# WKV mixing run beside the feed-forward chunks, and an even stream of maxima in attention, in a four-stage macaron kernel

## The chip, the cores and the metric

One core of one Trainium2 chip runs the whole kernel. The metric is the device time of one launch in microseconds (us), the median of the runs shown; a profiled execution of the same program gives the trace.

## What is computed

Activations are 2 x 1024 tokens of 128 features. Two layers follow each other, each a half-weighted feed-forward, a mixer, and the same feed-forward again:

```
x = x + 0.5 * ffn0(layernorm(x))       # F0A
x = x + wkv(layernorm(x))              # A0
x = x + 0.5 * ffn0(layernorm(x))       # F0B, the same weights
x = x + 0.5 * ffn1(layernorm(x))       # F1A
x = x + attention(layernorm(x))        # A1
x = x + 0.5 * ffn1(layernorm(x))       # F1B, the same weights
```

ffn0 is a top-2 mixture of 8 experts with hidden size 256 and two shared experts, with exact Gelu; ffn1 routes to 4 of 16 experts by groups, with Silu. The WKV mixer takes a blend of each token with the one before it, projects it to k, v and r, and forms, per feature,

```
k = exp(min(xm @ Wk.T, 60));  kv = k * (xm @ Wv.T)
wkv = decayed running sum of kv (the newest token has a weight of its own);  wk = the same of k, + 1e-9
out = (sigmoid(xm @ Wr.T) * wkv / wk) @ Wo.T
```

Attention has 8 heads of 32 features over 1024 keys, with an exact softmax.

## The kernel before

The program writes every engine's instruction queue by hand, with semaphores between the engines; each engine works through its queue in order. The 2048 tokens are four chunks of 512 (`NCH`, `CH`). A matmul in fp32r is split in three (`split3`, lines 775 to 777: high by high, low by high, high by low).

**A feed-forward chunk** is `main` on each engine. ffn0 has 20 units of 128 hidden features, four of them shared. Per unit u TensorE (PE) does the up product into one of three PSUM banks, the down product of unit u-4 (lines 867, 868, 870), and for every second unit a matmul that spreads the gate (line 859). ScalarE (ACT) applies Gelu (`hidden`, line 1291) and rounds the gated unit of before (line 1300); VectorE (DVE) multiplies by the gate (`gated`, line 1762); GpSimd (POOL) forms the low half of the gated unit (line 691). At the end `take` and `finish` turn the sum back to tokens (lines 1305, 881) and `add_half` (line 1768) adds it to x. `beside_unit` places the routing of the next chunk (`GATES0`) and the reading of the one after it (`READ0`: statistics, norm, transposes, split, router) behind given units. PSUM bank `T_BANK` serves transposes, gates and `finish`; bank `R_BANK` serves the router.

**The mixer A0** begins beside F0A's last chunk: `MIX_BESIDE` puts statistics, norm, transposes and the blend (`mix`) of its chunks 0 to 2 there. The rest is a stage of its own between F0A and F0B, with an order written out on each engine: on DVE `mix_sums` (cap, product with v, two scans at line 1843, the newest token's weight at lines 1846 and 1847), `mix_invert` (lines 1852, 1853), `mix_divide`, `mix_add`, with F0B's first reads and routing between them. ACT does `mix_exp` for Exp and `mix_gate` for a sigmoid by Tanh; POOL multiplies by it (`gate_average`); PE does the three products of a chunk (`mix_products`) and `mix_out` (line 977). The split of ffn1's weights (`split_f1`) stands beside F0A's third chunk.

**Attention** has 64 units of (head group, 512 queries, 128 keys); eight units are a phase. In a unit PE does four score matmuls (line 1120), the weighted sums of the unit before (line 1134, eight matmuls of 32 columns), and *halves*: matmuls (line 1083) that give the scores over which DVE takes the next phase's maxima (line 1941). A phase needs 32 halves; `HALF_RATE` places 5, 5, 5, 5, 5, 4, 3, 0 in its units, each into one of three banks. After the last of them `max_out` (DVE), `max_rows` (PE, line 1088) and two DMAs of ACT put the maxima into the query rows before the next phase starts. ACT takes the exponentials (line 1467); POOL adds those of two units (a pair) for each of four heads (line 757); `prob_sums` (PE, line 1144) sums these over keys, in the middle of each odd unit, for the pair before. DVE also inverts the sums of the phase before, in six parts (line 1962). Projections of the second batch entry (`STEP_RATE`) and the out products of the first (`OUT_UNITS`) stand in some phases.

Of the kernel before, what the change touches and what calls it, by code (L numbers as in the profile page):

```python
# [110 lines left out]
def macaron_kernel(nc, x_in, time_decay, time_first, time_mix, Wk, Wv, Wr, Wo, router_w, router_b, w1, b1, w2, b2,  # L111
                   sw1, sb1, sw2, sb2, Wq, Wkv_down, Wk_up, Wv_up, Wo1, gate_w, expert_up, expert_down,
                   shared_up, shared_down, out):
    with ExitStack() as ctx:
# [39 lines left out]
        class MixStage:  # L154


            def __init__(self, name, before):
# [7 lines left out]
                self.kvr = sem(name + "_kvr")  # L165
                self.ke = sem(name + "_ke")
# [175 lines left out]
        def chunk(n):  # L342
            return bass.ds(n * CH, CH)
# [39 lines left out]
        def hslot(S, u, gated):  # L383
# [3 lines left out]

        block = ctx.enter_context(nc.Block())
# [6 lines left out]
        GATES0 = dict(rank=4, order=5, pair=6, e2=6, comb=8, parts=9, ct=12, ce=12)  # L395
        READ0 = dict(stats=10, rs=10, norm=12, tr=15, xh=15, xl=15, router=17, lg=17, lt=19, sg=19, pw=18)
# [3 lines left out]
        MIX_BESIDE = {4: ("stats0",), 5: ("stats1",), 6: ("norm0",), 7: ("norm1",), 10: ("tr0", "xt0"), 11: ("mix0",),  # L400
                      13: ("tr1", "xt1"), 14: ("mix1",), 15: ("stats2",), 17: ("norm2",), 19: ("tr2", "xt2"), 20: ("mix2",)}
        MIX_BESIDE_POOL = {4: ("rs0",), 5: ("rs1",), 15: ("rs2",)}
# [5 lines left out]
        KVR = ((0, 1, 2), (3, 4, 5))  # L408
        MIX_IN = (R_BANK, R_BANK, R_BANK, T_BANK)
        MIX_OUT = (R_BANK, R_BANK, 4, T_BANK)  # L410
# [12 lines left out]
        BESIDE_LAST = {-2: ("stats0",), -1: ("stats1",), 6: ("norm0",), 7: ("norm1", "tr0", "xh0", "xl0"),  # L423
# [9 lines left out]
        def beside_unit(S, u, steps, nxt, far):  # L433

            order = ((GATES0, nxt), (READ0, far)) if S.ffn.gelu else ((GATES1, nxt), (READ1, far))
            for places, at in order:
                for step, place in places.items():

                    if S is F1B and places is GATES1 and at and at[1] == 1:
                        continue  # L440
                    if at and place == u and step in steps and (at[0] is S or at[1] == 0 or step in READ1):
                        steps[step](*at)
# [17 lines left out]
        HALF_RATE = (5, 5, 5, 5, 5, 4, 3, 0)  # L460
# [4 lines left out]
        def items_of(at):  # L465

            p, r = divmod(at, KT)
            items = []
            if p + 1 < PHASES:
                first = sum(HALF_RATE[:r])  # L470
                items += [("half", p + 1, first + k) for k in range(HALF_RATE[r])]
                if r == KT - 1:
                    items.append(("rows", p + 1, 0))
# [109 lines left out]
        def _(pool):  # L583
# [135 lines left out]
            def beside_mix(u):  # L719
                if u == 0:  # L720
                    first_states()
                run_named(MIX_BESIDE_POOL.get(u, ()), {"rs": lambda S, n: pow_ln(S, n, n % 2)}, A0)

            ffn(F0A, beside=beside_mix)
            pow_ln(A0, 3, 1)

# [7 lines left out]
            gate_average(0)  # L734
            gate_average(1)
            pow_ln(F0B, 0, 0)
            gate_average(2)
            pow_ln(F0B, 1, 1)
            gate_average(3)
            pow_route(F0B, 0)  # L740
            ffn(F0B, then=F1A)
# [29 lines left out]
        def _(pe):  # L771
# [52 lines left out]
            def gates_in(S, n):  # L824
                if S is F0B and not (isinstance(n, int) and n == 0):
                    pe.wait_ge(A0.xu, NCH)
# [6 lines left out]
            def tr_far(S, n):  # L833
                if S.ffn.gelu:
# [115 lines left out]
            def mix_in(S, n):  # L950
                if n in (1, 2):
                    pe.wait_ge(A0.xm, n)
                tr_in(A0, n, n % 2, MIX_IN[n])

            def mix_products(n):
                pe.wait_ge(A0.xm, n + 1)
                if n >= 2:
                    pe.wait_ge(A0.nd, n - 1)
                    pe.wait_ge(A0.sg, 2 * n - 3)
                for w in range(3):  # L960
                    c = slice(w * P, (w + 1) * P)
                    last = split3(ps[:, KVR[n % 2][w], :], a0w[:, 0, c], a0w[:, 1, c], xh[:, chunk(n)], xl[:, chunk(n)])
                last.then_inc(A0.kvr, 1)

            def mix_out(n):
                _, num, _ = mix_parts(n)
                pe.wait_ge(A0.rw, n + 1)
                if n == 0:
                    pe.wait_ge(A0.xm, 3)
                elif n == 1:  # L970
                    pe.wait_ge(A0.xu, 1)
                elif n == 2:
                    pe.wait_ge(A0.nd, 4)
                else:
                    pe.wait_ge(F0B.ce, 1)
                for t in range(TT):
                    last = mm(ps[:, MIX_OUT[n], t * P:(t + 1) * P], num[:, t * P:(t + 1) * P], a0o[:, :], start=True, stop=True)
                last.then_inc(A0.yd, 1)

            start(F0A)  # L980
            ffn(F0A, beside=lambda u: run_named(MIX_BESIDE.get(u, ()), {"tr": mix_in}, A0))
            mix_products(0)
            mix_products(1)
            mix_in(A0, 3)
            mix_products(2)
            mix_out(0)
            mix_products(3)
# [1076 lines left out]
```

## Time and profile before

| | us |
|---|---|
| median of 3 runs (824.52 to 825.33) | 825.31 |
| the profiled execution | 824.93 |
| its span, first to last instruction | 823.1 |
| busy in it: PE, DVE, ACT, POOL | 738.2, 569.1, 518.2, 523.9 |
| mean granted TensorE clock (share of full speed) | 0.950 |

The trace lists, for each instruction, its start and length, and which engine ended the idle time in front of it. Matmuls overlap: their spacing is the better measure, their listed width is more than that.

### The profile page before, as it was taken

What the parts mean: (1) busy time and instruction counts of PE and PEld (TensorE: products, weight loads), DVE (VectorE), ACT (ScalarE), POOL (GpSimd) and SP (SyncE); (2) the same over time, 40 slices, a digit from 0 to 9 for tenths busy, and PEclk for the clock granted to TensorE, in tenths of its full rate; (3) what the DMA queues carried; (4) which work ended last, traced back from release to release, by engine and by line L of the source; (5) the groups of instructions that cost most, each with busy time, mean ns of one, the idle gap of its engine ahead of it and who ended that gap; (6) DMA issues with size and microseconds to landing.
All of it is one profiled execution on the core that took longest, in us unless ns stands there. A gap on an engine that the chain in (4) does not pass through costs nothing.

```text
span 823.1 us, 11385 instructions
## 1 busy us (share of the span) xinstructions
PE 738.2 (90%) x3447; PEld 462.5 (56%) x3447; DVE 569.1 (69%) x1523; ACT 518.2 (63%) x908; POOL 523.9 (64%) x457
## 2 busy tenths in 40 slices
PE   3899999754699999998888799999999999999897
PEld 2677776533477777765656354444434434337665
DVE  5556466889973563766677976877678788575763
ACT  3888887421388888776655066565665555776665
POOL 4888798611297887875676045664766566647666
PEclk9999999875699999999999679999999999999999
DMA  9100011000000000000002650042024002000000
GB/s 237 43 0 0 1 84 45 1 0 0 1 1 1 0 1 0 1 2 0 1 0 52 131 126 2 0 94 62 2 50 105 2 16 114 2 2 1 13 14 26
DMA packets 20090, 25.36 MB, mean 31 GB/s; under 512 B 5788, under 2 KB 14408, under 8 KB 19784
## 3 DMA queue, kind: packets, MB, share of 16 engines
q1 hardware_dynamic: 18744, 24.60, 11.8%
q8 instruction: 25, 0.41, 0.2%
q10 hardware_dynamic: 1264, 0.14, 0.1%
q14 instruction: 25, 0.20, 0.1%
q0 software_dynamic: 32, 0.00, 0.0%
HBM read 8.35 MB, written 3.67 MB: 15 GB/s over the span
## 4 chain that ended last, share of the span: by engine, by line
PE 63%; DVE 22%; ACT 5%; issue 3%; POOL 3%; SPq 2%; DMA 1%; DVEq 0%; POOLq 0%; ACTq 0%
PE ps L1120 8%; PE ps L1134 7%; PE ps L1083 6%; PE ps L775 6%; PE ps L776 5%; PE ps L777 5%; PE ps L870 5%; PE ps L867 5%; PE ps L868 5%; PE ps L1144 4%; DVE hb L1762 3%; DVE mc L1941 2%; PE ps L859 2%; DVE mc L1936 2%; DVE xn L1593 2%
## 5 line engine op out<-in xcount | busy, mean ns | idle before, releaser
L691 POOL TENSOR_TENSOR qst<-hb,qst 128x512 fp32r<-128x512 f32 x144 | 187.1, 1305 | 68.5 <-ACT qst L1300 66.0
L1467 ACT ACTIVATE hb<-ps 128x512 f32<-128x512 f32 x256 | 142.1, 598 | 89.0 <-PE ps L1120 72.2
L1762 DVE TENSOR_TENSOR hb<-hb,ps 128x512 f32<-128x512 f32 x192 | 130.2, 685 | 78.8 <-PE ps L859 44.3
L1300 ACT ACTIVATE qst<-hb 128x512 fp32r<-128x512 f32 x240 | 150.9, 629 | 52.4 <-DVE hb L1762 51.4
L1941 DVE TENSOR_REDUCE mc<-ps 128x1 f32<-128x512 f32 x224 | 140.1, 678 | 40.3 <-PE ps L1083 40.2
L691 POOL TENSOR_TENSOR kst<-hb,qst 128x512 fp32r<-128x512 f32 x96 | 124.5, 1306 | 36.0 <-ACT qst L1300 35.5
L757 POOL TENSOR_TENSOR acc<-hb 128x512 f32<-128x512 f32 x63 | 80.0, 1289 | 88.4 <-ACT hb L1467 88.4
L1291 ACT ACTIVATE hb<-ps,b1T 128x512 f32<-128x512 f32 x160 | 109.6, 687 | 23.2 <-PE ps L777 22.5
L1120 PE MATMUL ps<-qst,kst 98*128 98x512 f32 x256 | 109.7, 444 | 1.8 <-ACT hb L1467 1.4
L868 PE MATMUL ps<-qst,kst 128*128 128x512 f32 x240 | 95.4, 398 | 0.0
L1120 PEld LDWEIGHTS ps<-qst,kst 98*128 98x128 f32 x256 | 47.7, 191 | 84.7 <-ACT hb L1467 58.0
L1083 PE MATMUL ps<-kst,qst 96*128 96x512 f32 x224 | 87.9, 421 | 0.9 <-DVE mc L1941 0.9
L775 PE MATMUL ps<-xh,qk 128*128 128x512 f32 (+1 forms) x160 | 78.1, 488 | 4.2 <-issue 3.7
L757 POOL TENSOR_TENSOR hb<-hb 128x512 f32<-128x512 f32 x40 | 50.5, 1282 | 32.0 <-ACT hb L1467 32.0
L1134 PE MATMUL ps<-hb,v_sb 128*32 128x512 f32 x512 | 68.2, 604 | 0.0
L867 PE MATMUL ps<-qst,kst 128*128 128x512 f32 x160 | 64.3, 402 | 0.1
L776 PE MATMUL ps<-xh,qk 128*128 128x512 f32 (+1 forms) x160 | 63.6, 398 | 0.0
L777 PE MATMUL ps<-xl,qk 128*128 128x512 f32 (+1 forms) x160 | 63.6, 398 | 0.0
L1291 ACT ACTIVATE hb<-ps 128x512 f32<-128x512 f32 x80 | 47.5, 595 | 21.5 <-PE ps L777 21.0
L1768 DVE SCALAR_TENSOR_TENSOR x<-ps,x 128x512 f32<-128x512 f32 (+1 forms) x16 | 11.1, 692 | 61.9 <-PE ps L881 61.9
L1083 PEld LDWEIGHTS ps<-kst,qst 96*128 96x128 f32 x224 | 43.3, 193 | 18.7 <-DVE mc L1941 13.2
L868 PEld LDWEIGHTS ps<-qst,kst 128*128 128x128 f32 x240 | 46.4, 193 | 10.4
(292 smaller groups left out, 1395.5 us busy)
## 6 DMA issues: line engine op xcount, KB each, us to landing
qst<-qk SPq DMA_DIRECT2D x48, 128.0 KB, 2.4
kst<-qk SPq DMA_DIRECT2D x48, 128.0 KB, 2.4
ffn_split<-qst SPq DMA_DIRECT2D x1, 1920.0 KB, 6.0
qst<-ffn_split SPq DMA_DIRECT2D x1, 1920.0 KB, 7.3
x<-in_L_attn_x_dram SPq DMA_DIRECT2D x2, 512.0 KB, 6.1
hb<-in_L_ffn_w_dram SPq DMA_DIRECT2D x1, 1024.0 KB, 8.5
out_dram<-x SPq DMA_DIRECT2D x4, 256.0 KB, 2.3
ffn_split<-kst SPq DMA_DIRECT2D x1, 640.0 KB, 9.1
```

Source lines behind the costliest of these rows:

```text
L691: nc.gpsimd.tensor_tensor(hidden_lo[u % SLOTS], hslot(S, u, True), hidden_hi[u % SLOTS].bitcast(F32), ALU.subtract).then_inc(hid_lo, 1)
L757: nc.gpsimd.tensor_tensor(pair_sum(pair, j), first[:, j, :], second[:, j, :], ALU.add).then_inc(A1.sm, 1)
L775: mm(out_ap, hi, rh, start=start, stop=False)
L868: mm(ps[:, Y_BANK, :], lo[:, c], hidden_hi[u % SLOTS], start=False, stop=False)
L1083: mm(ps[:, BANK_OF["half", p, i], :], qst[g][0:KROWS, qc, j, k * P:(k + 1) * P], kst[g][0:KROWS, j, half * CH:(half + 1) * CH], start=True ...
L1120: mm(ps[:, at % SC_BANKS, :], kst[g][0:ROWS, j, kt * P:(kt + 1) * P], qst[g][0:ROWS, qc, j, :], start=True, stop=True).then_inc(A1.sc, 1)
L1134: last = mm(ps[HD * j:HD * j + HD, 4, :], vv[:, b * KT + kt, c:c + HD], probs_of(at)[:, j, :], start=(kt == 0), stop=(kt == KT - 1))
L1291: A(hslot(S, u, u < f.NS), ps[:, U_BANKS[u % 3], :], f.act, bias=b1T[:, c:c + 1] if f.gelu else 0.0).then_inc(S.actd, 1)
L1300: A(hidden_hi[u % SLOTS], hslot(S, u, True), ACT.Copy).then_inc(hid_hi, 1)
L1467: A(probs_of(G * UN + n)[:, j, :], ps[:, at % SC_BANKS, :], ACT.Exp, scale=HD ** -0.5).then_inc(A1.ex, 1)
L1762: V.tensor_tensor(hslot(S, u, True), hslot(S, u, False), ps[:, G_BANKS[f.gate(u) % 2], :], ALU.mult).then_inc(S.gated, 1)
L1941: V.reduce_max(mc[:, k, i % 2:i % 2 + 1], ps[:, BANK_OF["half", p, i], :], AX.X).then_inc(A1.mxr, 1)
```

## The change

Mixing becomes a part of `main`: the eight chunks of F0A and F0B, and the first two of F1A behind them, form one list, and each engine runs through it, unrolled, with `run_beside` placing the steps of the mixer behind units of the chunk. Mixer chunk n is worked beside chunk n+1; its out product and addition stand in chunk n+2. The blend is formed in place in PSUM, the k product goes to `T_BANK`, the v and r products to `R_BANK`, one after the other. The split of ffn1's weights moves to F0A's first chunk.

```diff
+F0_ORDER = (*((F0A, n) for n in range(NCH)), *((F0B, n) for n in range(NCH)), (F1A, 0), (F1A, 1))
-GATES0 = dict(rank=4, order=5, pair=6, e2=6, comb=8, parts=9, ct=12, ce=12)
-READ0 = dict(stats=10, rs=10, norm=12, tr=15, xh=15, xl=15, router=17, lg=17, lt=19, sg=19, pw=18)
+GATES0 = dict(rank=4, order=5, pair=6, e2=6, comb=8, parts=9, ct=14, ce=14)
+READ0 = dict(stats=11, rs=11, norm=13, tr=16, xh=16, xl=16, router=18, lg=18, lt=20, sg=20)
-MIX_BESIDE = {4: ("stats0",), 5: ("stats1",), 6: ("norm0",), 7: ("norm1",), 10: ("tr0", "xt0"), 11: ("mix0",),
-              13: ("tr1", "xt1"), 14: ("mix1",), 15: ("stats2",), 17: ("norm2",), 19: ("tr2", "xt2"), 20: ("mix2",)}
+MIX_BESIDE = {4: ("out",), 5: ("add", "stats", "rs"), 7: ("norm",), 9: ("tr", "xt"), 10: ("mix",), 11: ("k",),
+              12: ("exp",), 13: ("kread", "cap"), 14: ("v", "kv"), 15: ("r", "ksum"), 16: ("tanh", "kvsum"),
+              17: ("rread", "sigmoid", "den", "num"), 18: ("eps", "invert0"), 19: ("gate", "invert1"),
+              20: ("invert2",), 21: ("invert3",), 22: ("divide",)}
+F1_SPLIT = {12: ("f1up",), 14: ("f1down", "f1uplow"), 16: ("f1downlow",)}
+def run_beside(u, p, steps):
+    if p == 0:
+        for name in F1_SPLIT.get(u, ()):
+            if name in steps:
+                steps[name]()
+    for name in MIX_BESIDE.get(u, ()):
+        n = p - 2 if name in ("out", "add") else p - 1
+        if name in steps and 0 <= n < NCH:
+            steps[name](n)
...
-BESIDE_LAST = {-2: ("stats0",), -1: ("stats1",),
+BESIDE_LAST = {-5: ("stats0",), -2: ("stats1",),
...
-HALF_RATE = (5, 5, 5, 5, 5, 4, 3, 0)
+HALF_RATE = HALVES // KT
+FIRST_HALVES = (5, 5, 5, 5, 4, 4, 4)
 def items_of(at):
     p, r = divmod(at, KT)
+    if r == KT - 1 and p + 1 < PHASES:
+        items.append(("rows", p + 1, 0))
+    p, r = divmod(at + 1, KT)
+    if p == 0:
+        first = sum(FIRST_HALVES[:at])
+        items += [("half", 1, first + k) for k in range(FIRST_HALVES[at])]
+    elif p + 1 < PHASES:
+        items += [("half", p + 1, HALF_RATE * r + k) for k in range(HALF_RATE)]
...
 # every engine, in place of ffn(F0A), the mixing stage and ffn(F0B):
+for p in range(2 * NCH):
+    main(*F0_ORDER[p], F0_ORDER[p + 1], F0_ORDER[p + 2], lambda u: run_beside(u, p, STEPS_MIX))
...
 # PE
+def mix_keys(n):
+    pe.wait_ge(A0.xm, n + 1)
+    mix_product(n, 0, T_BANK)
+def mix_values(n):
+    S, m = F0_ORDER[n + 3]
+    pe.wait_ge(S.xn, m + 1)
+    mix_product(n, 1, R_BANK)
+def mix_receptance(n):
+    pe.wait_ge(A0.kv, n + 1)
+    mix_product(n, 2, R_BANK)
+STEPS_MIX = {"tr": mix_in, "k": mix_keys, "kread": lambda n: pe.wait_ge(A0.ke, n + 1), "v": mix_values,
+             "r": mix_receptance, "rread": lambda n: pe.wait_ge(A0.sg, 2 * n + 1), "out": mix_out}
...
 def attend(G):
-            if j == 1 and at % 2 and at > 1:
-                prob_sums(at // 2 - 1)
         if at:
             weighted_sums(at - 1)
+        if at % 2 == 0 and at:
+            prob_sums(at // 2 - 1)
...
 # DVE
+def mix_stats(n):
+    if n:
+        dve.wait_ge(A0.xu, n)
+    stats_of(A0, n, A0.chain, 1, T_BANK)
 def mix(n):
-    xm = xn[:, h, :, :].rearrange("p t d -> p (t d)")
+    xm = ps[:, T_BANK, :]
...
+"norm": lambda n: normalise_beside(A0, n, A0.chain, 1, T_BANK)
...
+def mix_invert(n, part):
+    den, _, _ = mix_parts(n)
+    c = slice(part * P, (part + 1) * P)
+    last = V.reciprocal(den[:, c], den[:, c])
```

## Rows read from the trace of the kernel before

**Rows 1.** The page: the chain that ended last, by engine.

```profile
PE 63%; DVE 22%; ACT 5%; issue 3%; POOL 3%; SPq 2%; DMA 1%; DVEq 0%; POOLq 0%; ACTq 0%
```

**Rows 2.** Windows between chunk ends: length, busy time (instructions) by engine, granted clock, DMA.

```profile
core 0: us, PE busy (x) PEld busy (x) DVE busy (x) ACT busy (x) POOL busy (x), PEclk, DMA share, GB/s
...
127.16:166.73 39.57, 32.31 (x134) 23.91 (x133) 31.41 (x68) 23.37 (x39) 26.41 (x22) 0.91 0.00 1
166.73:226.00 59.27, 30.61 (x112) 22.35 (x111) 54.94 (x115) 15.65 (x26) 10.78 (x10) 0.65 0.00 0
...
258.40:291.07 32.67, 32.58 (x150) 24.76 (x150) 17.71 (x61) 26.40 (x45) 27.79 (x23) 1.00 0.00 0
...
sum 294.01, PE 256.57 PEld 192.13 DVE 195.36 ACT 201.49 POOL 204.74; mean PE 32.07 PEld 24.02 DVE 24.42 ACT 25.19 POOL 25.59
```

**Rows 3.** DVE groups from 140 to 226 us: count, busy us, mean ns.

```profile
L1853 DVE RECIPROCAL v_sb<-v_sb 128x512 f32<-128x512 f32 x4 | 13.4, 3353 | 0.1
L1843 DVE TENSOR_TENSOR_SCAN seq<-cols,seq,v_sb 128x512 f32<-128x512 f32 x8 | 10.0, 1293 | 0.1
...
L1846 DVE SCALAR_TENSOR_TENSOR v_sb<-v_sb,cols,seq 128x512 f32<-128x512 f32 x4 | 3.0, 752 | 0.1
...
L1839 DVE TENSOR_SCALAR v_sb<-v_sb 128x512 f32<-128x512 f32 x4 | 1.7, 419 | 0.0
```

**Rows 4.** One line's instructions, 127 to 226 us: ns least/median/most.

```profile
L1527 DVE TENSOR_TENSOR xl<-xn,xh x4: 693/1164/1661, 144.1 to 187.2; 128x512 fp32r<-128x512 f32 x4
```

**Rows 5.** Settled chunk: DVE in order of time, and POOL's group of powers.

```profile
270.12 0.69 DVE L1762 TENSOR_TENSOR hb<-hb,ps 128x512 f32<-128x512 f32 x1
270.72 0.87 DVE L1571 BATCH_NORM_STATS2 stats<-x 128x6 f32 x4
...
274.04 1.12 DVE L1586 SCALAR_TENSOR_TENSOR xn<-x,mv,ps 128x128 f32<-128x128 f32 x4
...
L680 POOL TENSOR_TENSOR rstd<-mv,neghalf 128x4 f32<-128x4 f32 x1 | 1.0, 1007 | 0.0
```

**Rows 6.** PE in order of time, 140 to 226 us.

```profile
145.81 0.65 PE L799 MATMUL ps<-ident,xn 128*128 128x128 f32 x4 [2.60 <-DVE xl L1527]
...
159.01 1.09 PE L799 MATMUL ps<-ident,xn 128*128 128x128 f32 x4 [3.52 <-DVE xn L1593]
...
160.32 0.63 PE L868 MATMUL ps<-qst,kst 128*128 128x512 f32 x1
...
224.60 1.16 PE L977 MATMUL ps<-a0o,v_sb 128*128 128x128 f32 x8
```

**Rows 7.** ACT in order of time: Tanh behind Exp, and the return to Gelu.

```profile
171.42 0.59 ACT L1402 ACTIVATE v_sb<-ps 128x512 f32<-128x512 f32 x1
...
221.75 1.28 ACT L1291 ACT_TABLE_LOAD   x1
223.05 1.27 ACT L1291 ACTIVATE hb<-ps,b1T 128x512 f32<-128x512 f32 x2
```

**Rows 8.** Windows of two phases of attention, columns as in rows 2.

```profile
582.88:614.04 31.16, 30.36 (x162) 12.96 (x163) 25.10 (x45) 18.78 (x36) 20.07 (x16) 1.00 0.06 12
...
712.75:738.30 25.55, 24.62 (x158) 8.95 (x160) 17.22 (x84) 18.57 (x38) 14.98 (x12) 1.00 0.00 1
```

**Rows 9.** PE in the middle of an odd unit of attention.

```profile
614.66 0.40 PE L1083 MATMUL ps<-kst,qst 96*128 96x512 f32 x1
615.00 0.63 PE L1144 MATMUL ps<-acc,ones 128*32 128x512 f32 x3
...
615.99 0.50 PE L1120 MATMUL ps<-qst,kst 98*128 98x512 f32 x1
```

**Rows 10.** PE at the end of attention, two blocks of eight in a row.

```profile
736.32 1.04 PE L1183 MATMUL ps<-hb,ones 128*32 128x512 f32 x8
737.18 1.04 PE L1134 MATMUL ps<-hb,v_sb 128*32 128x512 f32 x8
```

**Rows 11.** PE and POOL at the start of an odd unit of attention.

```profile
590.78 0.50 PE L1120 MATMUL ps<-qst,kst 98*128 98x512 f32 x1
...
591.99 2.53 POOL L757 TENSOR_TENSOR hb<-hb 128x512 f32<-128x512 f32 x2 [2.95 <-ACT hb L1467]
```

More of the change, by code:

```diff
@@ L368, in in_sbuf @@
         def in_sbuf(S, n):
-            return S.ffn.gelu and isinstance(n, int) and n == 0
+            return S is F0A and n == 0
         def routing(S, n, name):
@@ L440, in beside_unit @@
                         continue
-                    if at and place == u and step in steps and (at[0] is S or at[1] == 0 or step in READ1):
+                    if at and place == u and step in steps and (at[0].ffn is S.ffn or at[1] == 0 or step in READ1):
                         steps[step](*at)
@@ L465, in items_of @@
         def items_of(at):
+            items = []
             p, r = divmod(at, KT)
[L468 to L473, printed above, removed]
+            if r == KT - 1 and p + 1 < PHASES:
[6 more added lines that the diff above has]
+                items += [("half", p + 1, HALF_RATE * r + k) for k in range(HALF_RATE)]
             if at < len(STEP_RATE):
@@ L833, in tr_far @@
             def tr_far(S, n):
-                if S.ffn.gelu:
+                if S is F0B and n == 0:
+                    pe.wait_ge(F0A.ce, NCH)
+                elif S.ffn.gelu:
                     pe.wait_ge(S.ce, n)
@@ L947, in ffn, with mix_in @@
                 main(S, NCH - 1, (then, 0) if then else None, (then, 1) if then else None, beside)
[L950 to L955, printed above, removed]
-                pe.wait_ge(A0.xm, n + 1)
[L957 to L963, printed above, removed]
+            def mix_in(n):
+                tr_in(A0, n, 1, T_BANK)
@@ L1807, in main, with ffn @@
                     gated(*nxt, 3)
-            def ffn(S, then=None, beside=None, before_last=None):
+            def ffn(S, then=None, beside=None):
                 first = S.chain.n
@@ L1851, in mix_invert, with mix_first, mix_eps @@
+            def mix_first(n, base, k):
+                h = n % 2
+                val = tuple(mix_parts(n))[k]
+                return V.scalar_tensor_tensor(val, val, cols[:, 5:6], seq[:, base + h * CH:base + h * CH + CH], ALU.mult, ALU.add)
+            def mix_eps(n):
                 den, _, _ = mix_parts(n)
                 A0.chain(V.tensor_scalar(den, den, 1e-9, None, ALU.add))
-                A0.chain(V.reciprocal(den, den))
+            def mix_invert(n, part):
+                den, _, _ = mix_parts(n)
+                c = slice(part * P, (part + 1) * P)
+                last = V.reciprocal(den[:, c], den[:, c])
+                if part == TT - 1:
+                    A0.chain(last)
@@ L1862, in mix_add @@
                 xv = x[:, n * TT:(n + 1) * TT, :]
-                V.tensor_tensor(xv, ps[:, MIX_OUT[n], :].rearrange("p (t d) -> p t d", t=TT), xv, ALU.add).then_inc(A0.xu, 1)
-            STEPS_MIX = {"stats": lambda S, n: stats_of(S, n, S.chain, n % 2),
-                         "norm": lambda S, n: normalise(S, n, S.chain, n % 2), "mix": mix}
+                V.tensor_tensor(xv, ps[:, T_BANK, :].rearrange("p (t d) -> p t d", t=TT), xv, ALU.add).then_inc(A0.xu, 1)
+            STEPS_MIX = {"stats": mix_stats, "norm": lambda n: normalise_beside(A0, n, A0.chain, 1, T_BANK), "mix": mix,
+                         "cap": mix_cap, "kv": mix_kv, "ksum": lambda n: mix_sum(n, SK, 0), "kvsum": lambda n: mix_sum(n, SKV, 1),
+                         "den": lambda n: A0.chain(mix_first(n, SK, 0)),
+                         "num": lambda n: mix_first(n, SKV, 1).then_inc(A0.nd, 1), "eps": mix_eps,
+                         **{f"invert{k}": lambda n, k=k: mix_invert(n, k) for k in range(TT)},
+                         "divide": mix_divide, "add": mix_add, "f1uplow": split_f1_up, "f1downlow": split_f1_down}
@@ L1892, in _ @@
-            mix_divide(2)
-            rank(F0B, 0)
-            order(F0B, 0)
-            pair(F0B, 0)
-            split_lo(F0B, 1, F0B.chain)
-            mix_add(2)
-            comb(F0B, 0)
-            parts(F0B, 0)
-            mix_invert(3)
-            mix_divide(3)
-            mix_add(3)
-            gated(F0B, 0, 2)
-            gated(F0B, 0, 3)
+            for p in range(2 * NCH):
+                main(*F0_ORDER[p], F0_ORDER[p + 1], F0_ORDER[p + 2], lambda u: run_beside(u, p, STEPS_MIX))
```

204 lines of the change are left out of this document (67 added, 137 removed).

## The prediction

> **What bounds the kernel now.** I read the page first: TensorE (PE) carries 63% of the chain that ended last, VectorE (DVE) 22% [rows 1]. Then the windows cut at the ends of the eight chunks of the first two feed-forwards. The reader is to see two kinds of stretch. A settled chunk takes 32.67 us, PE is busy for 32.58 of it, and DVE is idle for 15: PE is the bound. From the end of F0A's third chunk the picture turns: the fourth chunk, with a part of the mixing beside it, takes 39.57 us, and then come 59.27 us in which DVE is busy for 54.94 and PE for 30.61, at a granted clock of 0.65 [rows 2]. The sum over seven chunks and the mixing is 294.0 us; seven settled chunks would be 228.7, so **the mixing costs 65.3 us now**, nearly all of it DVE's queue. In attention a phase of eight units without extra jobs takes 31.16 us with PE busy for 30.36, so a pair of units is 7.79 us, bound by PE; the last phase, which has no maxima, takes 25.55 [rows 8].
>
> **Part 1, mixing beside the chunks.** The own stage goes, and four chunks (the second of F0A to the first of F0B) each take one chunk of mixing.
>
> *PE.* Added per chunk: three products of three matmuls, the transposes in and the out product. 150 matmuls fill 32.58 us, 0.22 apiece with the short ones among them; I take 0.23 for a full one, so nine cost 2.1; four transposes are at most 0.65 and eight out matmuls at most 1.16 wide [rows 6], of which I take 0.4 and 1.0, as each overlaps its neighbour. Floor of such a chunk: 32.7 + 3.5 = **36.2**.
>
> *DVE.* Added per chunk: statistics 1.5 and norm 1.4 with their small copies [rows 5], the mix 2.1 (three of the 0.75 and 0.69 kind), cap and epsilon 0.4 each, the product with v 0.7, two scans 2.5, two first-token steps 1.5, the reciprocal 3.4 to 3.8 in four pieces, divide 0.7, add 0.7: about 16 [rows 3, 4]. Seven of them read only SBUF beside a GpSimd that is busy 27.8 of 32.7 us. The trace prices that: the subtraction with two SBUF inputs took 0.693 us at best and 1.661 at worst [rows 4]; I add 0.6 to each, 4 in all (ends 0 and 7). DVE then has 17.7 + 16 + 4 = 37.7 us of work: it alone would just fit over PE's floor.
>
> *ScalarE (ACT).* 26.4 us now [rows 2], plus four activations of about 0.6 to 0.7 and the table loads. One Exp now stands among the Gelus: a load of 1.28 us before it and one after [rows 7]. Tanh after Exp needed none; whether it shares Gelu's table no run shows, so two to four loads, and I take two. That is 32: not a bound by its sum, but each step waits in order.
>
> *GpSimd (POOL).* *GpSimd (POOL).* 27.8 now [rows 2], one power of 1.0 [rows 5] and one gate product of some 1.3 more: 30; the time that it is locked out in turn, up to 6, still fits under 43, and one gate product of 1.3, in all 30 of 27.8 before; its locked-out time of up to 6 still fits under 43, and would be next if a chunk came down to 38.
>
> *Where PE then stands still.* Counted from the start of the previous chunk's last addition. In the settled chunk DVE ends unit 10's gating at 270.12 + 0.69 - 258.40 = 12.4 [rows 5]. Ahead of it now come add, statistics and norm, 3.6 us, of which I let idle gaps take 1.5; mixing adds 2.1, so the mixed tokens are there at 16.6. PE is at the key product after eight steps of about 1.5, the out product, the transposes: 14.1. It **waits 2.5**, and every later up and down product is queued behind that wait. From then, ACT needs the key product and unit 12's up product (1.6), its Gelu and split (1.3), the load and the Exp (1.9): 4.8, and PE wants the bank's release at 3.7: **1.1**. The Gelu of unit 13 comes behind the load back (2.0), then DVE's gating (0.7) and the far chunk's norm (1.4), for which the value product waits since both use the reader's bank: 8.8 against PE's 6.7: **2.1**. From unit 15 on DVE carries two scans, both first-token steps, epsilon, two reciprocal pieces, five gatings and one subtraction, with their lock waits 12 us for PE's 9 or so; PE's last down product is late by **1.9**. Sum: 36.2 + 2.5 + 1.1 + 2.1 + 1.9 = **43.8 us** per mixing chunk. So four chunks cost 4 x 11.1 = 44.4 more; the weight splits of the later feed-forward, moved to the first chunk, where DVE has more to read, 1 (ends 0 and 3). SP's two copies of those splits start earlier with nothing queued near behind them: nothing. Gain: 65.3 - 45.4 = **19.9**. Ends: 36.2 per chunk gives 50, and 47 gives 7.
>
> One price speaks against this part. Each chunk now switches ACT's table away from Gelu and back, where the stage did it once for all. In the trace a Gelu began at 223.05, straight behind a load from 221.75 [rows 7], so a switch costs 1.28 here. The Trainium skill, "ScalarE: Activation LUTs", section "What ACT_TABLE_LOAD costs", adds a drain of about 1.38 us to each switch; by it the two in a chunk would cost some 2.8 more, an estimate from that page. By the row they don't, and the sum keeps 1.28.
>
> **Part 2, the maxima and the sums in attention.** Five halves a unit become four, and they start a unit earlier. The sums of probabilities leave the middle of the odd unit for the end of the even one. In the middle they take 0.34 to enter and 0.99 to run, where a matmul else follows after 0.23: 1.1, and a tenth more for the change back [rows 9]. At the stage's end such blocks stand back to back 0.86 apart [rows 10]. So PE gets back some 0.3 a pair, and with it the waits on DVE's fifth maximum, some 0.4 a pair: its own need falls to about 7.0. **What is late next** is POOL: the sums now end the even unit, so the next odd unit's first score stands behind them, and they themselves wait for four adds, of which the first can start only when the odd unit before has its first exponential. From a unit's first score to its first add took 1.21 us, an add 1.27 [rows 11]; 1.21 + 4 x 1.27 + 0.1 for the signal + 0.9 = **7.3 a pair**. Six phases gain 4 x 0.5 = 2 each, the first phase 1.5; the last, at 6.4 a pair now, is stretched to 7.3 and loses about 2; jobs that fall outside the loop take 1.5. Gain: **10** (ends 4, with the loop at 7.5, and 20, with PE's need alone). The statistics of the last feed-forward that move three units earlier cost nothing: DVE has a fifth of a phase idle [rows 8].
>
> **Sum.** 824.93 of the profiled execution - 19.9 - 10 = **795.0**; that execution is 0.4 under the median, so 795 stands for both.
>
> **Rivals.**
> *DVE by its sum alone.* If ACT's and PE's waits fall into each other's shadow, a chunk is DVE's 37.7 plus some 2 at the end: 39.6, and the time 778. For it: 15 us idle in a settled chunk [rows 2]. Against: the fourth chunk now, with three small steps in a row, stood still for 7 us though its DVE work was 31.4 [rows 2].
> *Dearer table switches.* Four loads instead of two, or a drain behind each: 2.6 a chunk on the path of Exp and the next Gelu, 10.4 in all: 805. The rows speak against the drain and are silent on Tanh. The page above is the rule for the drain.
> *Attention gives nothing:* the loop through POOL closes at today's 7.8, since DVE also reads SBUF there: 805.
> *The clock falls in the mixing chunks (slower).* After a wait of 2.60 us PE went on at full clock; after one of 3.52 us its matmuls were 0.63 us wide instead of 0.40, granted 1.2 GHz instead of 2.4 [rows 6, 9]. My longest wait is 2.5. If lock waits push the wait for the mixed tokens over 3.5 in each chunk, matmuls cost 0.2 more. From 37 such matmuls a chunk (7.5 us x 4 = 30) the whole gain is gone; with 80, half a chunk, it is 16 x 4 = 64: **859**. Against: PE is busy for over 80% of such a chunk, and the fourth chunk of before, with that wait in it, still had a granted clock of 0.91 [rows 2].
>
> **How the numbers follow.** My case 0.46; DVE alone 0.22; dearer switches 0.12; attention nothing 0.07; clock 0.07; the rest (PE's floor, about 766, or two losses together, about 815) 0.06. The range runs from 775, just under DVE's case, to 814, over both middle cases together with the lower end of the attention gain; some 0.2 lies outside or at its edges. What a measurement of this kernel can tell from no change is about 0.2%. Only the clock case lies on the slow side, so faster 0.92, same 0.01, slower 0.07.
>
> **What would show it.** Right: no stretch with DVE at 9 tenths and PE at 5 after F0A; four chunk ends some 43 to 44 us apart, the others at 33; in them PE idle before the key product behind DVE's split, before the value product behind the norm, and at the end behind POOL's split; two table loads a chunk. In attention a pair of units at 7.3 with PE idle before the sums behind POOL, and a longer last phase. Wrong: mixing chunks under 41 or over 47, half-clock matmuls inside them, four loads, or a pair of units under 7.1 or over 7.6.

## The result, and the profile after

The changed kernel takes **811.03 us** (median of four runs, 810.62 to 811.70) against 825.08: a ratio of 0.9832 with a 95% interval of 0.9818 to 0.9846, so 14 us faster where 30 were forecast. Its profiled execution took 810.97 us for a span of 809.2. The chain that ended last now has TensorE (PE) at 56% and VectorE (DVE) at 25%, against [rows 1]; PE's share fell, though the mixing stage is gone:

```profile
PE 56%; DVE 25%; ACT 10%; issue 5%; POOL 3%; DMA 1%; ACTq 1%; DVEq 0%; POOLq 0%
```

The windows of the four chunks that hold mixing and of the first without, cut as those of [rows 2] (columns: window, length, then busy time and instructions of PE, weight loads, DVE, ACT, POOL, then granted clock, DMA share, GB/s):

```profile
64.46:107.57 43.11, 36.98 (x165) 26.89 (x164) 35.10 (x91) 31.49 (x52) 29.20 (x26) 1.00 0.00 1
107.57:152.60 45.03, 38.83 (x170) 28.43 (x169) 36.06 (x92) 30.90 (x50) 30.27 (x26) 0.96 0.00 1
152.60:196.83 44.23, 38.87 (x170) 28.35 (x170) 35.83 (x92) 30.91 (x51) 30.31 (x26) 0.96 0.00 1
196.83:240.99 44.16, 37.56 (x170) 27.22 (x169) 35.82 (x92) 30.91 (x50) 30.28 (x26) 1.00 0.00 1
240.99:273.82 32.83, 32.74 (x154) 24.95 (x153) 18.18 (x62) 26.35 (x44) 28.80 (x24) 1.00 0.00 1
```

A mixing chunk takes 44.1 us on average; no engine is busy throughout. PE's waits in those four chunks (us in total, times, longest):

```profile
PE ps L780 <- DVE xl L1506: 10.7, 4, 2.7
PE ps L780 <- DVE xn L1563: 7.0, 4, 1.9
PE ps L780 <- ACT v_sb L1386: 2.7, 3, 0.9
PE ps L804 <- DVE xn L1563: 1.5, 3, 0.5
PE ps L780 <- DVE v_sb L1824: 1.2, 3, 0.4
```

The key product waits for the mixed tokens' split, the up product of a later unit for the exponential (0.9), the value product for the far chunk's norm, and the third product, by 0.4, for the product with v. Two of the four chunks show a granted clock of 0.96: they hold a stretch at 1.2 GHz, which the prediction had named as a sign of being wrong, but it costs next to nothing (44.23 us with it in the third, 44.16 without in the fourth; the first two average 44.07). Else the picture so far is the forecast one. Most of the time was lost behind it. Three pairs of units of attention in a phase without extra jobs, then its last unit and the next phase's first, the *end* of the phase:

```profile
564.24:571.50 7.26, 7.26 (x45) 3.18 (x41) 5.51 (x9) 4.88 (x10) 5.00 (x4) 1.00 0.01 2
571.50:578.76 7.26, 7.26 (x45) 3.18 (x41) 6.05 (x10) 4.45 (x8) 5.00 (x4) 1.00 0.00 0
578.76:586.01 7.25, 7.25 (x44) 3.18 (x40) 6.26 (x12) 4.45 (x8) 5.00 (x4) 1.00 0.00 0
586.01:590.65 4.64, 3.52 (x21) 1.62 (x17) 3.65 (x10) 2.40 (x5) 2.66 (x3) 1.00 0.03 7
590.65:597.14 6.49, 5.83 (x25) 1.96 (x25) 4.08 (x5) 2.77 (x5) 2.81 (x2) 0.74 0.80 173
```

Inside the phase a pair takes 7.26 us; across the end it takes 11.13. The same two units took 7.97 in the kernel before:

```profile
605.88:610.30 4.42, 3.62 (x26) 1.02 (x22) 2.90 (x8) 2.16 (x5) 1.90 (x2) 1.00 0.02 4
610.30:613.85 3.55, 3.55 (x22) 1.70 (x18) 2.78 (x5) 2.27 (x5) 3.15 (x3) 1.00 0.41 87
```

In order of time (start, us, engine, line, operation; in brackets the idle time before and what ended it), the end in the changed kernel reads:

```profile
586.48 0.17 DVE L1506 TENSOR_TENSOR m<-mneg,mr 128x16 f32<-128x16 f32 x1
586.80 0.27 PE L1079 MATMUL ps<-ident,m 128*32 128x128 f32 x1 [0.28 <-DVE m L1506]
587.10 0.27 ACT L1434 ACTIVATE mt<-ps 32x128 fp32r<-32x128 f32 x1
...
587.40 1.15 ACTq L1437 DMA_DIRECT2D qst<-mt  x2
...
588.60 1.57 ACT L1447 ACTIVATE hb<-ps 128x512 f32<-128x512 f32 x3 [1.23 <-PE ps L1111]
...
590.52 1.82 DVE L1940 TENSOR_TENSOR seq<-seq 128x512 f32<-128x512 f32 x1
590.65 0.50 PE L1111 MATMUL ps<-qst,kst 98*128 98x512 f32 x1 [0.84 <-DMA qst<-mt]
...
592.99 0.50 PE L1074 MATMUL ps<-kst,qst 96*128 96x512 f32 x1 [0.66 <-DVE mc L1910]
...
593.67 1.94 PE L1125 MATMUL ps<-hb,v_sb 128*32 128x512 f32 x8
```

The rows of maxima pass through DVE, PE, ACT and a DMA before the next phase's first score at 590.65; three exponentials stand behind the DMA's issue on ACT; DVE's division, 1.82 us here, stands ahead of the next maxima, so PE waits again at 592.99; from 593.67 eight matmuls take 1.94 us, where the same eight took 1.06 at 588.75. The window's granted clock is 0.74, a stretch at 1.2 GHz among 2.4.

Cut at each unit's first score, all of attention up to unit 63 adds up as follows (us, one profiled execution each; "ends" are the seven pairs of a phase's last unit and the next one's first, some with further jobs in them; "last" is the second to seventh unit of the phase without maxima; "inside" is all else):

| kernel | total | seven ends | last | inside |
|---|---|---|---|---|
| before | 256.1 | 59.4 | 19.7 | 177.0 |
| after | 260.9 | 68.3 | 22.6 | 170.0 |
| mixing alone | 255.9 | 59.4 | 19.7 | 176.8 |
| attention alone | 257.3 | 64.6 | 22.6 | 170.1 |
| sums in the odd unit's middle | 267.6 | 76.1 | 19.7 | 171.8 |
| sums at the odd unit's end | 259.5 | 69.9 | 21.3 | 168.4 |
| old stream, sums at the even end | 263.1 | 60.4 | 22.6 | 180.0 |
| early maxima | 262.4 | 64.7 | 22.6 | 175.1 |
| rows on SyncE | 256.6 | 64.1 | 22.6 | 169.9 |
| early maxima, odd end, rows on SyncE | 254.3 | 64.5 | 20.8 | 169.1 |

The change took 7.0 us out of the insides and put 8.9 into the ends and 2.9 into the last phase.

### The profile page after: what moved, and what is told of

Read it like the earlier page. It is cut to its first block, busy times and chain, and to the rows that moved or that the text cites. A ratio compares the mean times of both kernels' runs of the same rounds, so it can differ in the third digit from the quotient of the medians.

```text
span 809.2 us, 10819 instructions
## 1 busy us (share of the span) xinstructions
PE 727.9 (90%) x3447; PEld 456.6 (56%) x3447; DVE 577.1 (71%) x1541; ACT 524.7 (65%) x914; POOL 522.1 (65%) x457
## 4 chain that ended last, share of the span: by engine, by line
PE 56%; DVE 25%; ACT 10%; issue 5%; POOL 3%; DMA 1%; ACTq 1%; DVEq 0%; POOLq 0%
PE ps L1111 7%; PE ps L1125 6%; PE ps L1074 6%; PE ps L780 6%; PE ps L781 5%; PE ps L782 5%; DVE hb L1739 5%; PE ps L875 3%; PE ps L872 3%; PE ps L873 3%; PE ps L1135 3%; DVE mc L1910 3%; DVE mc L1905 2%; PE ps L864 2%; ACT qst L1290 2%
## 5 line engine op out<-in xcount | busy, mean ns | idle before, releaser
L1111 PE MATMUL ps<-qst,kst 98*128 98x512 f32 x256 | 107.3, 432 | 5.5 <-DMA qst<-mt 2.9
L1111 PEld LDWEIGHTS ps<-qst,kst 98*128 98x128 f32 x256 | 48.5, 192 | 64.6 <-ACT hb L1447 35.3
L780 PE MATMUL ps<-xh,qk 128*128 128x512 f32 x160 | 76.5, 478 | 6.3 <-issue 3.7
L1125 PE MATMUL ps<-hb,v_sb 128*32 128x512 f32 x512 | 69.9, 619 | 0.0
L781 PE MATMUL ps<-xh,qk 128*128 128x512 f32 x160 | 64.4, 402 | 0.0
L782 PE MATMUL ps<-xl,qk 128*128 128x512 f32 x160 | 64.2, 401 | 0.0
L1281 ACT ACTIVATE hb<-ps 128x512 f32<-128x512 f32 x80 | 47.4, 594 | 20.9 <-PE ps L782 20.4
L780 PE MATMUL ps<-xh,qst 128*128 128x512 f32 (+1 forms) x80 | 40.8, 509 | 0.0
```

The lines of the kernel that those rows point to most:

```text
L780: mm(out_ap, hi, rh, start=start, stop=False)
L1111: mm(ps[:, at % SC_BANKS, :], kst[g][0:ROWS, j, kt * P:(kt + 1) * P], qst[g][0:ROWS, qc, j, :], start=True, stop=True).then_inc(A1.sc, 1)
L1125: last = mm(ps[HD * j:HD * j + HD, 4, :], vv[:, b * KT + kt, c:c + HD], probs_of(at)[:, j, :], start=(kt == 0), stop=(kt == KT - 1))
L1281: A(hslot(S, u, u < f.NS), ps[:, U_BANKS[u % 3], :], f.act, bias=b1T[:, c:c + 1] if f.gelu else 0.0).then_inc(S.actd, 1)
```

## The experiments

Each was timed beside the kernel before on one chip; the ratios compare across chips, the microseconds less well (before: 823.6 to 824.4 there).

**One part at a time.** For the mixing alone, attention's streams are put back; for attention alone, that part is put into the kernel before:

```diff
-        HALF_RATE = HALVES // KT
+        HALF_RATE = (5, 5, 5, 5, 5, 4, 3, 0)
...
-                    if at % 2 == 0 and at:
-                        prob_sums(at // 2 - 1)
+                        if j == 1 and at % 2 and at > 1:
+                            prob_sums(at // 2 - 1)
...
-        BESIDE_LAST = {-5: ("stats0",), -2: ("stats1",),
+        BESIDE_LAST = {-2: ("stats0",), -1: ("stats1",),
```

> Only the mixing part of the change; attention is that of the kernel before (five halves a unit, the sums in the middle of the odd unit, the statistics where they were). Theory: the mixing gives what its chunk ends show, 17 at the end of F0B and 18.4 two chunks later, and attention takes the 4.5 back, so this kernel is at 806 to 808 us, ahead of the whole change. Rival: the two parts cost each other something, and mixing alone is no better than the whole, 811.

806.40 us, ratio 0.9789 (0.9766 to 0.9812): the theory's 806 to 808. By the ratio the mixing alone is worth 17.4 us.

> Only the attention part; the mixing keeps its own stage. Theory: slower than the kernel before by 4 to 6, 829 to 831 us, with the pairs inside a phase at 7.3 us and the pairs across a phase's end at 8.5 to 11. Rival (my prediction): faster by 10, 815.

825.49 us, ratio 1.0023 (1.0001 to 1.0046): 1.9 us slower, against a forecast gain of 10, but less than the theory's 4 to 6. The table says why: its insides and last phase are those of after, its ends are 3.7 shorter. The same instructions took 8.61 instead of 11.13 and 9.70 instead of 10.93 us at two ends, with no stretch at the lower clock. The two units of the first of these ends:

```profile
605.01:608.91 3.90, 3.51 (x22) 1.62 (x18) 2.91 (x8) 2.12 (x5) 1.90 (x2) 1.00 0.02 4
608.91:613.62 4.71, 4.41 (x25) 1.67 (x25) 3.68 (x7) 2.93 (x6) 3.65 (x3) 1.00 0.58 127
```

**Where the sums stand.**

```diff
-                    if at % 2 == 0 and at:
+                    if at % 2 and at > 1:
                         prob_sums(at // 2 - 1)
```

> The whole change, but the sums of probabilities stand at the end of the odd unit, behind its weighted sums, and no longer at the end of the even one. They still stand next to matmuls of their own kind, and GpSimd has a unit more to be done. Theory: the loop through GpSimd is open, so a pair inside a phase falls from 7.26 to PE's need of 7.0 (18 pairs, 4.5 us), the last phase gets back the 2.9 that it lost, and the pairs across an end, where the exponentials stand behind the rows' copy and DMA issue, get back some 0.3 to 0.7 each: 800 to 803 us. Rival: PE's own need and the rows' DMA set the pairs, GpSimd only follows: 809 to 811, and only the last phase is shorter.

813.19 us, 0.9878 (0.9858 to 0.9898): no better than after. The theory fell. A pair inside is 7.23 us with PE busy for all of it, so PE's own need is 7.23, not 7.0; and each of the last four ends has a wait of 2.2 us before the rows' transpose, where after has one of 0.3. Windows of the phase's last inner pair and of the unit behind it, GpSimd (POOL), DVE and PE in that unit, and PE's waits for the rows in attention:

```profile
577.27:584.50 7.23, 7.23 (x45) 3.29 (x41) 6.06 (x12) 4.45 (x9) 5.07 (x4) 1.00 0.00 0
584.50:591.70 7.20, 4.37 (x29) 1.88 (x25) 6.06 (x13) 2.73 (x6) 2.97 (x3) 1.00 0.02 5
```

```profile
585.71 1.26 POOL L762 TENSOR_TENSOR acc<-hb 128x512 f32<-128x512 f32 x1 [1.61 <-ACT hb L1447]
585.77 1.23 DVE L1920 COPY m<-mr 128x16 f32<-128x16 f32 x1
586.91 0.16 DVE L1506 TENSOR_TENSOR m<-mneg,mr 128x16 f32<-128x16 f32 x1
587.23 0.27 PE L1079 MATMUL ps<-ident,m 128*32 128x128 f32 x1 [2.23 <-DVE m L1506]
```

```profile
PE ps L1079 <- DVE m L1506: 9.2, 5, 2.2
```

In the changed kernel the sums at the end of the even unit before covered the negation of the maxima; moved away, PE reaches the rows' transpose 0.9 us earlier. The other 1.06 us of the longer wait are the copy above: it took 0.17 us in after and 1.23 here, beside GpSimd's add.

> The whole change, but the sums of probabilities go back to the middle of the odd unit; the maxima stay four a unit and a unit early. Theory: no loop through GpSimd, PE pays the change of kind of matmul again (0.3 a pair): 7.5 us inside a phase, the last phase back at 25.6, the ends shorter by 0.3 to 0.7 each: 808 to 811 us, and the pairs across an end still some 0.5 longer than before, since the halves and the rows now stand in the same unit. Rival: the whole loss is the sums' place, and this is at 803 to 805, with the ends as before.

Its edit puts the sums back as in the first diff, the stream of maxima stays. 817.43 us, 0.9928 (0.9908 to 0.9949): slower than either expected. The last phase is 19.7 again, so its 2.9 were the price of the sums' place; the same 9.2 us of waits for the rows stand at the ends, which take 76.1.

```diff
-        HALF_RATE = HALVES // KT
+        HALF_RATE = (5, 5, 5, 5, 5, 4, 3, 0)
...
```

> The whole change, but the maxima keep the old stream (five a unit, then 4, 3 and none in a phase's last unit); only the sums stand at the end of the even unit. Against the mixing alone (806.4) this shows the sums' place by itself. Theory: a pair with ten maxima falls from 8.03 to 7.7, TensorE's own need, 5 to 6 in all; the last phase pays 2.9 to the loop through GpSimd, the moved statistics up to 2, and the ends stay at the 8 of before, since no maxima and rows meet in one unit: 803 to 806 us, so the uniform stream is what costs the rest of the 811. Rival: the loop through GpSimd holds up every pair and every end, 810 to 812.

811.64 us, 0.9847 (0.9829 to 0.9865): the rival's number, by another way. The ends stay at 60.4, though PE now waits for the rows' landing at them (5.4 us with 0.9 at the start of attention), which the sums in the middle of a phase's last unit had covered before:

```profile
PE ps L1107 <- DMA qst<-mt: 5.4, 7, 1.1
```

A pair with ten maxima falls only from 8.04 to 7.95; the unit with the moved statistics takes 7.83 where its like take 4.41 (with a stretch at 1.2 GHz in it; 6.21 in attention alone without one), the last phase 2.9 more. Under the old stream, moving the sums brings nearly nothing and costs the last phase.

**The chain at a phase's end.** The maxima are spread so that a phase's last unit but one has a single one:

```diff
-        HALF_RATE = HALVES // KT
-        FIRST_HALVES = (5, 5, 5, 5, 4, 4, 4)
+        HALF_RATE = (4, 5, 4, 5, 4, 5, 4, 1)
+        FIRST_HALVES = (5, 5, 5, 5, 5, 5, 2)
...
```

> The whole change, but a phase's maxima are spread 4, 5, 4, 5, 4, 5, 4, 1 over its eight units in place of 4 in each, so that the last unit but one has a single one and VectorE's negated maxima, and with them the rows' transpose, copy and DMA, are ready some 2.5 us earlier at each phase's end. Theory (formed from the two runs with the sums elsewhere, in which TensorE waited up to 2.2 us for the rows at every end): the end of a phase is a chain of maxima, negation, transpose, copy, DMA, score, and that chain is what the uniform stream made late. The pairs across an end then fall from 8.5 to 11 us to 7.5 to 9, and the time from 811 to 803 to 806 us. Rival: ScalarE's two DMA issues ahead of three exponentials set the end; then nothing changes, 810 to 812.

813.12 us, 0.9861 (0.9844 to 0.9877): slower than both. The ends fell by 3.6, but the insides rose by 5.1. The 3.6 are no more than the two stretches at the lower clock, which this execution lacks at its ends: they add up to 64.7, and to 64.6 in attention alone, though six of the seven now hold nine maxima instead of eight. Of the 5.1, 2.0 lie in two units behind the moved statistics, where this execution has such a stretch. Three pairs inside a phase:

```profile
566.18:573.78 7.60, 7.60 (x45) 3.47 (x42) 6.10 (x10) 4.83 (x9) 5.00 (x4) 1.00 0.01 2
573.78:581.37 7.59, 7.59 (x46) 3.47 (x42) 6.65 (x11) 4.45 (x8) 5.01 (x4) 1.00 0.00 0
581.37:588.62 7.25, 6.85 (x41) 2.69 (x37) 5.93 (x12) 4.45 (x8) 4.99 (x4) 1.00 0.00 0
```

A pair with nine maxima pays for the ninth; the third pair has three fewer than after's and still takes 7.25, PE busy for 6.85 of it; for the other 0.4 its sums wait for GpSimd's adds:

```profile
PE ps L1135 <- POOL hb L762: 0.4, 1, 0.4
```

That is the loop through GpSimd, forecast at 7.3: it gives nothing back for a unit with less work.

The rows' DMAs of all phases but the first are issued by SyncE, ahead of its own copies for the second batch entry:

```diff
+            def rows_in(p):
+                sp.wait_ge(A1.mte, p + 1)
+                ...
+                    sp.dma_start(qst[...], mt[...]).then_inc(A1.mrow, 16)
...
+                if p:
+                    return
                 act.wait_ge(A1.mte, p + 1)
                 ...
```

> The whole change, but the two DMAs that put the rows of maxima in place are issued by SyncE (idle there) and no longer by ScalarE, where three exponentials of the unit stand behind them. Theory of the chain of maxima: ScalarE gets back up to 1.15 us at each of seven ends, but the score behind the rows waits for the same landing: 1 to 3 us in all, 808 to 810. Rival (ScalarE's issue sets the end): 0.8 to 1.2 at each end, 802 to 805.

806.01 us, 0.9774 (0.9758 to 0.9790): below the theory's 808 to 810 and at the edge of the rival's figure. The two units of the end shown above for after:

```profile
583.41:588.14 4.73, 3.51 (x22) 1.62 (x18) 3.74 (x10) 2.44 (x5) 3.52 (x3) 1.00 0.09 20
588.14:592.19 4.05, 4.05 (x25) 1.77 (x25) 3.26 (x5) 2.77 (x5) 1.93 (x2) 1.00 0.93 200
```

The first is as long as before the edit: PE still waits 0.96 us for the rows' landing, as the theory said. The second lost its half-speed stretch. Of the 4.2 us that the ends gave back, 2.3 are at this end and 1.8 at the last, the two that had such a stretch in after (the granted clock of the last end's second unit was 0.73 there); the changes at the other five cancel. Since attention alone was without them with the issue still on ACT, the rival's mechanism, 0.8 to 1.2 at each end, is not borne out. Nor is it shown that the edit took the stretches away. The run with a Tanh in the mixing, below, has the attention of after unchanged, and its same two units are:

```profile
577.34:582.02 4.68, 3.52 (x21) 1.62 (x18) 3.69 (x10) 2.38 (x5) 2.70 (x3) 1.00 0.03 7
582.02:586.06 4.04, 4.04 (x24) 1.77 (x25) 2.98 (x5) 2.75 (x5) 2.88 (x2) 1.00 0.74 160
```

Its last end took 9.74, also at full clock, and its seven ends 64.7. Against such ends the 64.1 of this run are some 0.5 better; the 5 us between the medians are measured, their cause is in part open.

> The whole change, but the two statistics of the last feed-forward's first chunks stay where the kernel before had them, in the last two units of the sixth phase. Theory: the unit of 6.23 us falls to 4.1 and the last units of that phase pay 0.5 to 1: 809 to 810.5 us. Rival (prediction: costs nothing where it was moved to): 811.

Its edit is the last pair of lines of the first diff. 810.07 us, 0.9813 (0.9790 to 0.9836), not to be told from after. The unit of 6.23 us fell to 4.09, and the sixth phase's end rose from 9.50 to 13.11. Neither place was free, but the 13.11 overstate it: in the profiled execution (813.78 us) the end's second unit ran at a granted clock of 0.68.

**The mixing chunk.**

```diff
-                A(ek, ps[:, T_BANK, :], ACT.Exp).then_inc(A0.ke, 1)
+                A(ek, ps[:, T_BANK, :], ACT.Tanh).then_inc(A0.ke, 1)
```

> The whole change, but the key's exponential of the mixing is a Tanh, which stood among the Gelus without a table load: so no chunk switches ScalarE's table (part of the computation replaced: exp(k) by tanh(k)). Theory (waits one behind the other: 0.9 for the reading of the keys and part of the 1.9 for the value product hang on the loads): 1 to 2.5 us a chunk, 801 to 807. Rival (the waits have other work beside them, VectorE's queue sets the chunk): under 0.3 a chunk, 810 to 811.

This kernel leaves the mixer's exponential out. 803.40 us, 0.9741 (0.9724 to 0.9757); the profiled execution took 798.92. By chunks, two of the four:

```profile
64.00:104.90 40.90, 36.74 (x165) 26.69 (x163) 35.16 (x91) 29.17 (x50) 29.68 (x25) 1.00 0.00 1
147.40:189.40 42.00, 37.34 (x170) 27.30 (x169) 35.92 (x91) 28.38 (x49) 30.31 (x26) 1.00 0.00 1
```

All four average 41.8, 2.3 less: nearly all of the two loads' 2.56 us lies on the path, and DVE works as long as before.

```diff
-                last = V.reciprocal(den[:, c], den[:, c])
...
+                    A0.chain(V.reciprocal(den[:, 0:2], den[:, 0:2]))
```

> The whole change, but the reciprocals of the mixing are left out (four pieces of 0.9 us of VectorE's work a chunk; the division multiplies by the decay in place of the inverse, and the key's exponent is scaled by a thousandth to keep the values small). Theory (the waits for key product, exponential and value product lie ahead of these pieces, only the chunk's last wait of under 2 us lies behind): 0.3 to 1.5 us a chunk, 805 to 810 us. Rival (VectorE's queue sets a mixing chunk): 3.6 a chunk, 796 to 798.

This kernel leaves the division by the sums out. 809.50 us, 0.9827 (0.9807 to 0.9847). DVE's busy time falls by 3.1 us a chunk, the chunks from 44.1 to 43.9:

```profile
152.96:197.39 44.43, 38.41 (x171) 28.52 (x170) 32.83 (x88) 30.82 (x51) 30.22 (x26) 0.96 0.00 1
```

So the rival "DVE by its sum" is out, and the inversion, which stands behind the norm, costs next to nothing.

**Put together.** Early maxima, sums at the odd end, rows on SyncE, statistics late:

> The whole change with all that the runs so far point to, put together: the maxima spread 4, 5, 4, 5, 4, 5, 4, 1, the sums at the end of the odd unit, the rows' DMAs issued by SyncE, the statistics in the last two units of the sixth phase. Theory: the earlier maxima alone brought nothing because the loop through GpSimd (7.25 us a pair) took what the last pair gave, and the sums at the odd unit's end alone brought nothing because TensorE then waited 2.2 us for the rows at each end; together both waits go, a phase without extra jobs comes to 29.5 to 30.5 us, and the time to 796 to 802 us. Rival: VectorE's maxima, five in a unit, or the landing of the rows take their place; no better than with the rows on SyncE alone, 805 to 808.

806.28 us, 0.9793 (0.9767 to 0.9819): the rival's number. A phase without jobs comes to 30.3, as the theory had it, but the late statistics stretch a unit to 6.83, most of it at 1.2 GHz (granted 0.54). The same with the statistics where the change put them:

> As the run before it with all four put together, but with the two statistics where the change put them, three units and one unit earlier: there the first stands in a unit with five maxima, the second behind the negated maxima in the unit that has a single one. Theory: in that run the end of the sixth phase and the two units behind it took 5.65, 5.89 and 6.83 us where other ends have 4.85, 3.54 and 4.04, since both statistics stood ahead of a phase's first maxima; moved, 4 to 5 of these 5.9 come back and 1 to 2 are paid in the earlier unit: 802 to 804 us, the fastest of all here. Rival: the statistics cost the same wherever they stand, 806.

804.85 us, 0.9766 (0.9749 to 0.9782), a little over the theory's 802 to 804; with the rows on SyncE alone (0.9774), from which it can't be told apart, the fastest that keeps the whole computation. Both beat the change, but their intervals overlap that of the mixing alone, 0.9789: by the ratios the new attention, so mended, is worth one to two microseconds over the old, which is not clear of the noise. Two inner pairs and an end of that last kernel:

```profile
564.49:572.17 7.68, 7.62 (x45) 3.47 (x41) 5.65 (x10) 5.22 (x10) 5.06 (x4) 1.00 0.01 2
579.76:586.40 6.64, 6.64 (x42) 2.80 (x38) 5.63 (x10) 3.86 (x7) 4.89 (x4) 1.00 0.00 0
586.40:591.25 4.85, 4.30 (x29) 1.87 (x25) 3.82 (x11) 3.00 (x6) 2.68 (x3) 1.00 0.05 11
591.25:594.80 3.55, 3.55 (x22) 1.71 (x18) 3.37 (x7) 2.15 (x4) 2.74 (x2) 1.00 0.67 143
```

PE is busy for 22.1 of these 22.7 us: here it is PE's own work that remains.

## Why the prediction was right and wrong

**The mixing (19.9 forecast, 17.4 measured alone).** Chunks of 44.1 against 43.8. The waits were sized well: 2.7 for 2.5 at the key product, 0.9 for 1.1 behind the exponential (in three of the four), 1.75 on average for 2.1 at the value product. The first is in part luck: the three terms said to make 14.1 add up to 13.4, PE stood ready at 13.5, and the mixed tokens came at 16.2 instead of 16.6. Two more terms missed and cancelled: the floor of 36.2 was too low (PE is busy for 38.1 on average, 37.6 in the fourth chunk, at full clock throughout), and the 1.9 at the chunk's end did not come (0.2). Over the window of the 294.01 us, from the end of the first chunk to the end of F0B, the profiled execution takes 275.51: a gain of 18.5, where 65.3 - 44.4 = 20.9 was forecast. F1A's first chunk adds 1.5, but by chance: before it held a stretch at the lower clock (23.10 us at 0.93), and attention alone, with the same chunk, took 21.49. The first chunk, with the weight splits, ended 1.55 later where 1 was charged; that can't be told from scatter, as the changed kernels' traces end it between 62.2 and 64.7 and the two with the old chunk at 62.9 and 63.5. The table loads were two, 1.28 us each, and Tanh needed none (ACT in order of time):

```profile
171.78 1.28 ACT L1386 ACT_TABLE_LOAD   x1
173.07 0.60 ACT L1386 ACTIVATE v_sb<-ps 128x512 f32<-128x512 f32 x1
173.69 1.28 ACT L1281 ACT_TABLE_LOAD   x1
174.99 0.69 ACT L1281 ACTIVATE hb<-ps,b1T 128x512 f32<-128x512 f32 x1
...
184.00 0.59 ACT L1391 ACTIVATE v_sb<-ps 128x512 f32<-128x512 f32 x1
```

The Gelu starts at 174.99, straight behind its load. The Trainium skill, "ScalarE: Activation LUTs", section "What ACT_TABLE_LOAD costs", adds a drain of about 1.38 us to each switch; the measurement decides, there is none here.

**Attention (10 forecast, 1.9 lost alone, 4.8 in after's profiled execution).** The step that failed is "**Six phases gain 4 x 0.5 = 2 each**". Three of the four pairs did what it says: the inside of each of the six phases shrank by 1.4 to 1.8 us (in the one that took in the statistics, without the 2.1 that they add), and the pair came at 7.26 for 7.3. The fourth pair was charged the same 7.3, and it is another one. The old stream had no maxima in a phase's last unit and five in the next; [rows 8] averaged that pair into 7.79. The new stream put four into each (none at the last end, as before), on top of rows, DMA and division. Free of waits that pair would be about 7.5 (PE's 7.23 and the rows' 0.27); it took 8.6 to 11.1, seven times, where the old ones took 7.9 to 9.8. "What is late next" was answered with GpSimd; at the ends it is the chain from the maxima through negation, transpose and copy to the DMA. At the end shown, PE's work rose from 7.17 to 7.56 us and its waits from 0.80 to 1.16, in the run with a Tanh, which had no stretch there (8.72 us); the 2.4 more in after are the wait of 0.66 and the stretch. Over all seven ends some 5.2 of the 8.9 us stay without the two stretches: 1.0 comes with the moved sums under the old stream (60.4), the rest with the even stream. At the last end, which has no maxima in either, it was 8.79 before, 9.13 with the sums moved alone and 9.74 with both.

Smaller: PE's own need was 7.23, not "about 7.0", and the sums' move saved 0.1 to 0.2 of the 0.3 a pair (7.95 for 8.04 under the old stream, 7.26 for 7.44 under the even one). The first phase lost 0.5 in place of gaining 1.5. The last was stretched by 2.9, about 2 forecast; its own 7.3 against 6.4 makes 2.7 for three pairs. "The statistics ... that move three units earlier cost nothing" was wrong: DVE's idle fifth of a phase does not lie ahead of a maximum for which PE waits. The statistics end with an addition of eight columns that took 1.20 us, the maxima start behind it, and PE waits for them (DVE, then PE):

```profile
643.55 1.20 DVE L1555 TENSOR_TENSOR mv<-mv,plus_eps 128x8 f32<-128x8 f32 x1
644.68 1.87 DVE L1910 TENSOR_REDUCE mc<-ps 128x1 f32<-128x512 f32 x3
```

```profile
645.41 0.50 PE L1074 MATMUL ps<-kst,qst 96*128 96x512 f32 x1 [2.03 <-DVE mc L1910]
```

**The sum.** In the profiled executions 17.9 of the gain are there when attention starts, attention takes back 4.8, and what follows gives 0.9: 14.0.

**The rivals.** "Attention gives nothing" (805) had the right place and the wrong mechanism and price: the loop closed at 7.25, not 7.8. "Dearer table switches" fell with the two loads and the Gelu straight behind its own. The clock rival had the wrong price and the wrong condition. Two of the four mixing chunks did hold a stretch at 1.2 GHz, though no wait there passed 2.7 us: it came behind waits of 0.89 and 1.84 at 132.59 and of 2.68 at 168.81, and not behind 2.67 at 213.03, so the length of one wait does not decide. In these chunks, where PE stands still for 6 us anyway, it cost under 0.1 us; the two ends of attention with such a stretch took 3.7 more.

**What stays open.** Why an end falls to the lower clock in one execution and not in another. In after the two stretches are worth about 3.7 us against attention alone, and the same instructions went without them there and in the run with a Tanh; no run isolates the cause, and only one execution of each kernel has a trace. A mixing chunk free of table loads that keeps the exponential was not tried.

## What to carry to other kernels

A price for the mean pair of a loop holds only if all pairs are alike: where work is spread evenly, look first at what the uneven schedule had left empty, for a hand-over through several engines may have been hidden there. Where two bounds lie within 0.1 us of each other (here PE's 7.23 and the loop's 7.25), opening one of them shows nothing. And the place of a block of matmuls may be worth more as the cover of another engine's short chain than for its own start-up. What an edit gives is to be read between traces at the same clock: the same code differed by 3.4 us in attention. The sum for a mixing chunk, worked out wait by wait, came within 0.3 us, with misses that cancelled; the ends of phases had been given no such sum.

## What the runs showed of the hardware

A DVE copy of 16 columns took 1.23 us beside GpSimd's adds (585.77 above), 0.17 at another end (586.40 in after); the division at the same end took 1.82, 1.03 and 0.68 us in after, with the rows on SyncE and in attention alone. The Trainium skill, "SBUF — State Buffer", section "SBUF: two separate sides", says that the pair of ports which the two engines share is locked for a whole instruction; 1.23 is about one GpSimd add (1.28). That such a short instruction on the path of the rows can cost seven times its own length was not in the prediction, which priced the lock in the mixing and, as a rival, in the loop through GpSimd. The statistics' addition of eight columns, 1.20 us at 643.55 in after, took 0.17 at 431.96.

The same instructions of attention ran with and without a stretch at 1.2 GHz, by some 2.5 us at one end. At 593.67 in after it began behind two waits of 0.84 and 0.66 us, much shorter than the wait of 3.52 from which the prediction drew its rival; the run with a Tanh had a wait of 0.89 at the same place, and none of these stretches.
